# Attention in row groups: scores of one sequence beside maxima of the next, with the masks on TensorE

## What was changed

- Each head's rows are now filled by transfers straight from the split queries and keys (`hl` to `qk`): 12 for a sequence, 4 more for the maxima; the selecting matmuls, the block matrix and the add of the maxima on VectorE go. The maxima are transposed into 16 rows (`mT`).
- A score matmul takes the 26 rows of one head, a maximum matmul 24. Chunk c holds the scores of two heads of sequence s in two row groups and the maxima of two heads of s + 1 in the other two; st and mx are each filled and emptied once a chunk. Scores come as one triangle of 384 columns for each head, maxima too, so there are 8 reductions of 768 elements instead of 12 of 512.
- The causal mask of the scores is a bf16 matmul into st; the selects on GpSimd go.
- Value matmuls take two heads' columns in turn into one accumulation (18 output rows), so that two copies of `pv` instead of four follow.
- The first normalisation moves to s + 3 and the routing to s - 2: 22 steps instead of 20. One chunk of the shared layer moves into the last step.

```diff
@@ tiles
-        qk_hi = asb("qk_hi", [P, 2 * S], F32R)
-        qk_lo = asb("qk_lo", [P, 2 * S], F32R)
-        kp = asb("kp", [P, G, S], F32R)
-        kbd = asb("kbd", [P, 3, G, HG, S], F32R)
-        q = asb("q", [P, 3, G, QPAD], F32R)
-        vaug = asb("vaug", [P, 3, TB, H, VCOLS])
-        nmax = asb("nmax", [P, TB, H])
-        mpad = asb("mpad", [P, TB, H, HROWS], F32R)
+        qk = asb("qk", [P, 3, G, 2, S], F32R)
+        vaug = asb("vaug", [P, 3, TB * H // 2, 2 * 3 * VCOLS])
+        m3 = asb("m3", [P, 2, H // 2, 3])
+        mp = asb("mp", [P, 2, TB, H], F32R)
+        mT = asb("mT", [H, 2, S], F32R)
...
@@ steps
+                step(s, s % 3, 0 <= s + 3 < B, 0 <= s + 2 < B, 0 <= s + 1 < B, 0 <= s < B, 0 <= s - 1 < B, 0 <= s - 2 < B, 0 <= s - 3 < B)
+
+            for s in range(-3, 3):
                 part(s)
-            with eng.Fori(0, (B - 4) // 3) as r:
+            with eng.Fori(0, (B - 7) // 3) as r:
                 for u in range(3):
-                    step(r * 3 + (2 + u), (2 + u) % 3, True, True, True, True, True)
-            for s in range(B - 2, B + 2):
+                    step(r * 3 + (3 + u), u, True, True, True, True, True, True, True)
...
@@ sync
+                def head_rows(pair, slots):
+
+                    if not front:
+                        return
+                    for j in (2 * pair, 2 * pair + 1):
+                        for k in slots:
+                            first, step_ = ((0, 2), (0, 3), (1, 1))[k]
+                            src = hl[j * HROWS:(j + 1) * HROWS, first:first + step_ + 1:step_, :]
+                            dst = qk[j * HROWS + k * DK:j * HROWS + (k + 1) * DK, pn]
+                            sp.dma_start(dst.bitcast(F32), src.bitcast(F32)).then_inc(sem(f"kq{pair}"), 16)
+
+                def max_rows(half, do, seq, buf):
+
+                    if not do:
+                        return
+                    wait_apart(sp, sem(f"mT{half}_ready"), seq + 1, (consts, CONSTS))
+                    for part in range(2):
+                        dst = qk[KROWS + part:P:HROWS, buf, half * HALF:(half + 1) * HALF, 0, :]
+                        sp.dma_start(dst.bitcast(F32), mT[part * 8:(part + 1) * 8, half, :].bitcast(F32)).then_inc(sem(f"qm{half}"), 16)
+
+                max_rows(1, core, s, p)
                 if front:
-
-                    wait_apart(sp, sem("kp_ready"), n + 1, (consts, CONSTS))
-                    wait_apart(sp, sem("st7"), n - 2, (consts, CONSTS))
-                    wait_apart(sp, sem("kbd_landed"), n * 64, (consts, CONSTS))
-                    sp.wait_ge(sem("cleared"), 3)
-                    for j in range(HG):
-                        rows = slice(j * HROWS, (j + 1) * HROWS)
-                        sp.dma_start(kbd[rows, pn, :, j, :].bitcast(F32), kp[rows].bitcast(F32)).then_inc(sem("kbd_landed"), 16)
+                    wait_apart(sp, sem("st"), (n - 2) * CHUNKS, (consts, CONSTS))
+                    wait_apart(sp, sem("kq1"), n * KQ, (consts, CONSTS))
+                    wait_apart(sp, sem("kq0"), n * KQ, (consts, CONSTS))
+                    wait_apart(sp, sem("hi_ready"), n + 1, (consts, CONSTS))
+                    sp.wait_ge(sem("cleared"), 1)
+                head_rows(1, (0,))
+                head_rows(0, (0,))
+                if front:
+                    wait_apart(sp, sem("lo_ready"), n + 1, (consts, CONSTS))
+                head_rows(1, (1, 2))
+                max_rows(0, top, m, pm)
+                head_rows(0, (1, 2))
                 if post:
 
...
@@ gpsimd
-            for a in range(3):
-                gp.memset(kbd[:, a].rearrange("p g j c -> p (g j c)").bitcast(U32), 0).then_inc(sem("cleared"), 1)
...
-                def mask(*chunks):
-
-                    for c in chunks if core else ():
-                        wait_apart(pool, sem(f"exp{c}"), s + 1, (consts, CONSTS))
-                        v = prob[:, c % 4, :, 0:S]
-                        i = gp.affine_select(out=v, in_=v, compare_op=ALU.is_ge, fill=zero, base=0,
-                                             pattern=[[0, 2], [0, 2], [1, P]], channel_multiplier=-1)
-                        if c % 2:
-                            i.then_inc(sem(f"mask{c // 2}"), 1)
...
@@ scalar
+                def ctx_out(do, pair, seq):
+                    if do:
+                        wait(eng, sem(f"pv{2 * pair + 1}"), seq + 1)
+                        if pair == 0:
+                            wait(eng, sem("ctx_mm"), seq)
+                        sc.copy(ctxT[:, pair, :], pv[:, pair * S:(pair + 1) * S]).then_inc(sem(f"ctx{pair}"), 1)
...
-                def queries():
-                    if front:
-                        wait(eng, sem("q_mm"), n + 1)
-                        eng.wait_ge(sem("q_clear"), 3)
-                        sc.copy(q[:, pn, :, 0:S], big[:].rearrange("p b (g c) -> p (b g) c", g=2)).then_inc(sem("q_ready"), 1)
+                        wait(eng, sem("kq0"), n * KQ)
+                        wait(eng, sem("kq1"), n * KQ)
+                        sc.copy(hl[:, 0:4:2, :], rope1[:].rearrange("p (a c) -> p a c", a=2)).then_inc(sem("hi_ready"), 1)
+
+                def max_rows(half, do, seq):
+                    if do:
+                        wait(eng, sem(f"mT{half}_mm"), seq + 1)
+                        wait(eng, sem(f"qm{half}"), seq * 32)
+                        sc.copy(mT[:, half, :], (big[0:H, 1, 0:S] if half == 0 else tiny[0:H, 0:S])).then_inc(sem(f"mT{half}_ready"), 1)
...
@@ vector
+                def maxima(c):
+
+                    if top:
+                        wait(dve, sem("max"), m * CHUNKS + c + 1)
+                        if c % 4 == 0:
+                            wait(dve, sem(f"mp{c // 4}_ready"), m)
+                        first = (c // 2 % 2) * HG + 2 * (1 - c % 2)
+                        ve.tensor_reduce(m3[:, c // 4, first:first + 2, :], mx[:, :, 0:3 * P].rearrange("p b (k c) -> p b k c", k=3),
+                                         AX.X, ALU.max, negate=True).then_inc(sem("nmax"), 1)
+
+                def max_rows(half, do, seq):
+
+                    if do:
+                        wait(dve, sem("nmax"), seq * CHUNKS + 4 * half + 4)
+                        ve.tensor_tensor(out=m3[:, half, :, 1], in0=m3[:, half, :, 1], in1=m3[:, half, :, 2], op=ALU.min).then_inc(sem(f"mmin{half}"), 1)
+                        wait(dve, sem(f"mmin{half}"), seq + 1)
+                        wait(dve, sem(f"mT{half}_mm"), seq)
+                        src = m3[:, half].rearrange("p (g j) k -> p k j g", g=HALF)[:, 0:TB]
+                        hi = mp[:, half, :, 0:8].rearrange("p t (j g) -> p t j g", g=HALF)
+                        lo = mp[:, half, :, 8:16].rearrange("p t (j g) -> p t j g", g=HALF)
+                        ve.tensor_copy(hi, src).then_inc(sem(f"mhi{half}"), 1)
+                        wait(dve, sem(f"mhi{half}"), seq + 1)
+                        ve.tensor_tensor(out=lo, in0=src, in1=hi.bitcast(F32), op=ALU.subtract).then_inc(sem(f"mp{half}_ready"), 1)
...
-                def queries_less_max():
-                    if top:
-                        wait(dve, sem("mT_mm"), m + 1)
-                        wait(dve, sem("q_ready"), m + 1)
-                        v = q[:, pm, :, 0:S]
-                        ve.tensor_tensor(out=v, in0=v.bitcast(F32), in1=big[:].rearrange("p b (g c) -> p (b g) c", g=2),
-                                         op=ALU.add).then_inc(sem("qm_ready"), 1)
-
...
@@ tensor
+                def corners(bank):
+                    return bank.rearrange("p (b c) -> p b c", c=P)[:, 0:3:2, :]
+
+                def scores_and_maxima(c):
+
+
+                    g, pair = c // 2, c % 2
+                    if core:
+                        if c % 4 == 0:
+                            wait(pe, sem(f"qm{c // 4}"), (s + 1) * 32)
+                        wait(pe, sem("exp"), s * CHUNKS + c)
+                    if top:
+                        if c < 2:
+                            wait(pe, sem(f"kq{1 - pair}"), (m + 1) * KQ)
+                        wait(pe, sem("nmax"), m * CHUNKS + c)
+                    for kb in range(TB):
+                        keys = slice(kb * P, (kb + 1) * P)
+                        cols = slice(kb * S, kb * P + S)
+                        for jj in range(2) if core else ():
+                            j = 2 * pair + jj
+                            rows = slice(j * HROWS, j * HROWS + MROWS)
+                            mm(st[:, jj, cols], qk[rows, p, g, 1, keys], qk[rows, p, g, 0, kb * P:S], start=(kb == 0), stop=False)
+                        for jj in range(2) if top else ():
+                            j = 2 * (1 - pair) + jj
+                            rows = slice(j * HROWS, j * HROWS + KROWS)
+                            mm(mx[:, jj, kb * P:kb * P + (kb + 1) * P], qk[rows, pm, g, 0, keys], qk[rows, pm, g, 1, 0:(kb + 1) * P], start=(kb == 0), stop=False)
+                    if core:
+                        for jj in range(2):
```

(160 more changed lines are left out.)

434 lines of the change are left out of this document (159 added, 275 removed).

## What the kernel has to compute

```python
def attn(x, Wq, bq, Wk, bk, Wv, bv, Wo, bo):      # x = layernorm(input), B, S = 16, 256
    q, k, v = x @ Wq.T + bq, x @ Wk.T + bk, x @ Wv.T + bv
    q, k, v = split_heads(q), split_heads(k), split_heads(v)   # 16 heads of 8
    q, k = rope(q), rope(k)
    scores = einsum('bhqd,bhkd->bhqk', q, k) / sqrt(8)
    scores = where(tril, scores, -inf)
    e = exp(scores - max(scores, -1))
    ctx = einsum('bhqk,bhkd->bhqd', e / (sum(e, -1) + 1e-8), v)
    return merge_heads(ctx) @ Wo.T + bo
x = x + attn(layernorm(x))
x = x + ffn(layernorm(x))     # shared GEGLU layer, top 2 of 12 experts
```

## The kernel as it stood

| | before |
|---|---|
| median of three runs | 700.72 us (697.17 to 701.4) |
| the profiled execution's own time | 699.07 us |
| span of its profile | 697.3 us |
| PE, PEld busy | 81%, 64% of the span |
| DVE busy | 67% |
| ACT busy | 49% |
| POOL busy | 52% |
| DMA packets, data | 40172, 49.22 MB |
| granted TensorE clock, mean | 0.929 |

### One profiled run, no edit

The page is one execution under the profiler, slowest core; times in us unless marked ns, Lnnn a source line. Parts: engine busy times, 40 slices in busy tenths (PEclk is TensorE's granted clock), DMA queues, the critical chain, the costliest instruction groups (busy, mean ns, idle before and its releaser), DMA issues.

```text
span 697.3 us, 15915 instructions
## 1 busy us (share of the span) xinstructions
PE 568.2 (81%) x4295; PEld 447.7 (64%) x4327; DVE 470.3 (67%) x1308; ACT 345.1 (49%) x698; POOL 362.7 (52%) x496
## 2 busy tenths in 40 slices
PE   0571989889888988898889878878899999999930
PEld 0340767667666766676667554445799999999930
DVE  2151577877777787778777743576688888878825
ACT  2210656556455655565556444344466666666620
POOL 7330444676567666766667554614334443443436
PEclk9776999999999999999999988989999999999985
DMA  8127011110211011101110100194021211112128
GB/s 251 41 56 278 9 25 42 50 54 6 53 49 50 7 54 49 53 6 51 49 53 10 48 23 24 44 398 114 20 61 50 60 50 56 56 52 58 48 92 274
DMA packets 40172, 49.22 MB, mean 71 GB/s; under 512 B 6881, under 2 KB 34086, under 8 KB 39632
## 3 DMA queue, kind: packets, MB, share of 16 engines
q1 hardware_dynamic: 29808, 31.39, 15.4%
q0 software_dynamic: 4960, 13.82, 6.0%
q10 hardware_dynamic: 5376, 3.68, 1.7%
HBM read 26.96 MB, written 12.14 MB: 56 GB/s over the span
## 4 chain that ended last, share of the span: by engine, by line
PE 68%; DVE 12%; issue 8%; DMA 4%; ACT 3%; POOL 2%; SPq 2%; DVEq 1%; POOLq 0%; ACTq 0%
PE pv L1361 7%; PE pv L1122 5%; PE st L1105 5%; PE mx L1141 4%; PE big L1173 4%; PE big L1369 4%; PE st L1106 4%; PE mx L1138 3%; PE st L1347 2%; PE mx L1347 2%; PE big L1086 2%; PE st L1349 2%; PE big L1255 2%; PE st L1348 2%; PE mx L1349 2%
## 5 line engine op out<-in xcount | busy, mean ns | idle before, releaser
L755 DVE TENSOR_REDUCE nmax<-mx 128x2 f32<-128x512 f32 (+1 forms) x192 | 126.3, 684 | 57.3 <-PE mx L1139 26.5
L573 ACT ACTIVATE prob<-st 128x768 f32<-128x768 f32 x128 | 103.9, 811 | 76.0 <-PE st L1106 73.9
L533 POOL DMA_INDIRECT ydram<-yo,xr x75 | 73.9, 985 | 107.4 <-ACT yo L700 102.8
L440 POOL TENSOR_SCALAR_AFFINE_SELECT prob<-prob 128x512 f32<-128x512 f32 x128 | 81.6, 642 | 59.6 <-ACT prob L573 59.1
L1105 PE MATMUL st<-q,kbd 128*128 128x256 f32 x256 | 81.4, 339 | 3.7 <-ACT prob L573 3.4
L463 POOL DMA_INDIRECT routed<-pay,pos_i x64 | 65.6, 1024 | 26.8 <-issue 20.9
L1106 PE MATMUL st<-q,kbd 128*128 128x256 f32 x256 | 67.5, 285 | 0.0
L1141 PE MATMUL mx<-kbd,q 128*128 128x512 f32 x128 | 65.3, 525 | 1.9 <-DVE nmax L755 1.8
L689 ACT ACTIVATE gl<-fgl 128x384 f32<-128x384 f32 x75 | 39.4, 525 | 51.0 <-DVE fgl L1037 51.0
L1361 PE MATMUL pv<-we,actT 128*128 x450 | 62.4, 275 | 1.2 <-ACT actT L693 1.2
L1361 PEld LDWEIGHTS pv<-we,actT 128*128 128x128 f32 x450 | 60.6, 191 | 1.7 <-issue 1.7
(11 more groups left out here) (173 smaller groups left out, 1441.5 us busy)
## 6 DMA issues: line engine op xcount, KB each, us to landing
kbd<-kp SPq DMA_DIRECT2D x64, 128.0 KB
xr<-routed SPq DMA_DIRECT2D x77, 65.0 KB, 1.8
we<-in_we POOLq DMA_DIRECT2D x1, 4608.0 KB, 17.9
be_row<-in_be SPq DMA_DIRECT2D x1, 4608.0 KB, 19.9
be_row<-ydram SPq DMA_DIRECT2D x16, 256.0 KB, 5.2
we<-in_we SPq DMA_DIRECT2D x1, 2304.0 KB, 8.4
x2T_all<-x2T SPq DMA_DIRECT2D x16, 128.0 KB, 2.1
out<-be_row ACTq DMA_DIRECT2D x8, 256.0 KB, 3.9
```

Of the source, the lines that this page charges most:

```text
L440: i = gp.affine_select(out=v, in_=v, compare_op=ALU.is_ge, fill=zero, base=0, pattern=[[0, 2], [0, 2], [1, P]], channel_multiplier=-1)
L533: gp.indirect_dma_start(out=ydram, out_offset=bass.IndirectOffsetOnAxis(ap=xr[:, k, D:D + 1].bitcast(U32), axis=0), in_=yo[:, k, :], in_of ...
L573: sc.activation(prob[:, c % 4], st[:, :, 0:PCOLS], ACT.Exp).then_inc(sem(f"exp{c}"), 1)
L755: ve.tensor_reduce(dst, src, AX.X, ALU.max, negate=True).then_inc(sem(f"nmax{k}"), 1)
```

## On the chip

New time over old: 1.170, so slower.

The changed kernel takes 819.55 us (813.05 to 821.09) against 698.94 us for the kernel before on the same chip: a ratio of 1.170, 95% interval 1.166 to 1.175. It is 17% slower, where 674 us had been forecast.

The account below looks back on a forecast made before the run. TensorE was taken to bound the attention step of 22.4 us. From 700.7 us, 22 saved in 16 sequences, some 4 at the start and 2 in the tail, less 2 given back, made 674 us, between 640 and 708.

Parts of the forecast that it names:

- Row groups run beside each other, a chunk takes 0.8 us: Attention, TensorE: about 0.8 us a chunk with four mask matmuls, 6.5 us a step where scores and maxima took about 8.
- TensorE's work falls from 22 to 17 us a step: Attention: packing matmuls gone (1.8 us a step), scores and maxima in row groups; TensorE from 22 to about 17 us.
- VectorE's work falls from 17 to near 15 us a step: Attention: the add of 1.2 us a step goes; VectorE, near 15 us, is not the bound by itself.
- The reduction takes 0.95 us, and a chunk with reduction and semaphores 2 us: Attention: 768 elements estimated from 684 ns for 512; each chunk waits for exponential and reduction, 2 us, eight times 16.
- The other work, unevenly placed, brings a step to 21 us: Attention: 3 us of projection behind chunk 0 and routing behind 1 and 2 bring the step from 16 to 21 us.
- The strongest way to the slower side: Attention: row groups in series, a chunk 1.2 us or more, with lockstep a step 24 us: 722 us; slower given 0.16.
- The start saves 4 us, more steps give back 2, the moved chunk saves 2: Ends: key-tile clearing and 1 MB of constants leave the start; two partly filled steps added; feed-forward chunk moved into tail.
- the 1.4 us a step that the forecast counted on: Attention: a step of 22.4 us was to fall to 21; 16 sequences times 1.4 us is 22 us.

Follow-up runs that it names:

- the lockstep put into the kernel before: The kernel before, without row groups, each score chunk also waiting for the reduction of the maxima issued just ahead of it: 812.80 us, ratio 1.160.

## Review

### Why the prediction was wrong

**The main cause.** The changed kernel is 121 us slower (819.6 against 698.9 us) because five entries in two engine queues stand one place too early. On ScalarE the copies of `cxT`, `xnT` and `x2T` stand ahead of the exponentials of chunks 4, 6 and 7, and on VectorE the addition that makes the values and the first residual sum stand ahead of the reductions of chunks 3 and 5. Each waits for matmuls that TensorE issues only behind that chunk. Each of the two engines took its queue in order, so the exponential or the reduction, whose input is long there, waits too, and with one buffer for each score tile the next chunk waits for it. With the five entries moved behind, and nothing else, the kernel took 701.3 us (1.003 of the kernel before, 1.000 to 1.006); with the three of ScalarE alone 730.8 us. That gain holds both what the late entries cost by themselves and the clock that came back with them.

**The clock is the second part, and hangs on the first.** The granted clock of the middle of the attention fell from 0.96 to 0.71, alternating between its levels of 1.2 and 2.4 GHz, and a chunk at the lower level took 1.8 us instead of 1.05. Added idle matmuls on 128 rows brought it to 0.94 and the time to 780.2 us, so the clock is worth at least 39 us. With the five entries moved the clock came to 0.91 by itself. A step at the full clock throughout took 26.9 us with the idle matmuls and the old queue order, of which 2.8 us are more TensorE work, and 20.8 us with the entries moved; so the order by itself costs between 3.3 and 6.1 us a step, an estimate from these two traces. Over 16 steps, and with at least 39 us for the clock, that leaves 50 to 80 of the 121 us to the order itself and 40 to 70 to the clock.

What makes the clock fall stays open. TensorE's share of busy time does not order the runs: 74% busy with the lockstep put into the kernel before left 0.95; with the scores and maxima apart, in two row groups at a time, 85% busy gave 0.68; and 80% busy with the idle matmuls on 32 rows gave 0.64, where 73% with the same on 128 rows gave 0.94. The Trainium skill (TensorE: Matmul & The Clock Gate, What's actually happening) says that a gate sets this clock by how busy TensorE has lately been. The runs agree in that work added to TensorE on 128 rows moved it from 0.71 to 0.94, but a share of busy time does not tell where it comes to.

**Point by point.**

- *Row groups run beside each other, a chunk takes 0.8 us.* Right in the main: the first four score and maximum matmuls of a chunk start within 0.01 us of each other. At the full clock TensorE goes on to its next work 0.8 to 1.0 us behind the chunk's first matmul, and the last mask matmul ends after 1.05 us, 0.25 us later than forecast. The Trainium skill (TensorE: Matmul & The Clock Gate, Packing small matmuls) says that such tiles overlap; the trace agrees, with the 0.01 us above.
- *TensorE's work falls from 22 to 17 us a step.* The terms named for it, 1.8 us of packing and 1.5 of scores and maxima, make 3.3 and not 5, and 22 was the length of a step. Its busy time was 20.0 us a step before and is 16.6 in a step at the full clock with the entries moved, 3.4 less.
- *VectorE's work falls from 17 to near 15 us a step.* It did not: 16.1 to 17.1 us in the steps at the full clock with the entries moved, against 16.5 to 18.0 us in such steps before.
- *The reduction takes 0.95 us, and a chunk with reduction and semaphores 2 us.* Right: 0.955 us, and from chunk to chunk 2.1 to 2.4 us, where nothing stands ahead of the reduction or the exponential.
- *The other work, unevenly placed, brings a step to 21 us.* This is the step that failed: 29.5 us was measured. It held only on two conditions that it did not name, the queues in the right order and the full clock: with the five entries moved, the steps at the full clock took 20.8 to 21.1 us. It took each gap as the longer of TensorE's other work and the reduction, as if ScalarE and VectorE were free when a chunk was ready. The order of their queues, which the diff shows, was never laid beside TensorE's. The strongest way to the slower side was looked for in TensorE (row groups in series, 722 us), and lay in the other two queues.
- *The clock* stood in no term of the sum, though the forecast itself had TensorE stand still in each chunk. It fell from 0.96 to 0.71, worth at least 39 us here.
- *The start saves 4 us, more steps give back 2, the moved chunk saves 2.* The first exponential came 14.5 us earlier, not 4, and the drain was 13.3 us longer; near zero together, so their sum was off by little.

**Where the expected gain went.** With the queues in order the kernel is no faster than before either: 22.1 us a step on average against 22.0. Yet the 1.4 us a step that the forecast counted on are there, at the full clock. One step each, columns as in the stretches above (length, then busy time of TensorE, its weight loads, VectorE, ScalarE and GpSimd, then the clock and DMA): the kernel before, the changed kernel, the changed kernel with the idle matmuls on 128 rows, and the changed kernel with the five entries moved.

```profile
298.82:320.96 22.14, 19.99 (x184) 15.18 (x185) 16.57 (x53) 12.92 (x24) 14.20 (x22) 1.00 0.15 42
```

```profile
358.28:389.24 30.96, 22.56 (x201) 14.10 (x200) 16.91 (x53) 10.54 (x21) 10.12 (x16) 0.72 0.18 40
```

```profile
278.68:305.61 26.93, 19.37 (x229) 13.57 (x228) 16.56 (x51) 10.66 (x21) 10.11 (x16) 1.00 0.20 42
```

```profile
309.26:330.08 20.82, 16.64 (x201) 10.93 (x200) 17.05 (x53) 10.83 (x22) 10.06 (x17) 1.00 0.27 59
```

Between 100 and 375 us the steps at the full clock take 22.1 to 22.7 us in the kernel before (six) and 20.8 to 21.1 us with the entries moved (four). The others take 23.6 to 24.0 us before, at 0.93 of the clock, and 22.4 to 25.9 us now, at 0.81 to 0.92: a lower clock takes most of the gain back. The rest goes at the ends. The first step takes 25.0 us where it took 21.0, and the drain behind the last exponential 14 us more, against a first exponential 16 us earlier. TensorE's busy share is down from 91 to 80%, and what it waits for most is the reduction on VectorE, 44.5 of 280 us; these waits are within the 21 us that were forecast. Whether a second buffer for the maxima would free it was not tried.

### What to carry to other kernels

When a pipeline has in-order queues and single buffers, write each engine's order beside the order of the engine that feeds it, and for each entry ahead of a critical one ask whether its input is issued before or behind that chunk; one place too early costs a round trip. Here, with the share of the clock, the five gaps behind such entries shrank by 0.3 to 2.7 us each when they were moved (medians of the thirteen middle steps). Small, cheap instructions with long idle time ahead of them and a critical instruction right behind are how this looks in the groups of a profile. When work is taken off TensorE, look at its granted clock as well: a step of the same instructions took 20.8 us at 1.00 and up to 25.9 us at 0.81.

### What the runs showed of the hardware

- Four matmuls of 24 or 26 rows in four row groups, of 256 and 128 columns, started within 0.01 us of each other; the eight of a chunk took about 0.44 us before the first mask matmul. With two row groups at a time and the scores' masks between, a chunk took 1.5 us against 1.05.
- At 0.50 of the clock eight matmuls of 256 columns and sixteen value matmuls took 3.76 and 1.48 us, at 1.00 1.97 and 0.85.
- 28 bf16 matmuls of 256 columns a step brought the granted clock of the attention from 0.71 to 0.94 on 128 rows and to 0.64 on 32, and the times were 780 and 918 us.
- TensorE standing still for a quarter of the time, waiting for at most 2.1 us ahead of a score chunk, left the clock at 0.95 in the kernel with scores on all 128 rows; it was 0.71 in the one with row groups, which differs in other things too.
